# Gates on the logits, mixture rows as tokens, the causal softmax on 64-column tiles, and spare matmuls ahead of the last mixture, in one fused transformer kernel

## The edit

It has four parts.

1. **Gates on the logits.** The two best are found on the shifted logits (best: those equal to 0), not on the probabilities, and need no exponential for it; 15 operations in a chain are left of 22, and the exponential is asked for only ahead of the eleventh. In the last chunk ScalarE makes the exponential in place of GpSimd, with a small operation ahead that loads its table and one behind that loads Gelu's again.
2. **Mixture with tokens as rows.** `second_layer(f, i, banks)` makes one tile of 128 tokens by 8 experts by 64 channels, with the hidden layer as the stationary operand and 64x64 quadrants; it stands at steps 23, 25 and 27. VectorE adds the biases (`add_bias`, 512 elements), multiplies by the gates (`weigh`) and sums the eight parts and the residual (`add_parts`, 9 x 64 elements). Transposes of the gates, spreading, `result` and ScalarE's copy of a bank are gone. GpSimd writes the residual into the parts, tile by tile.
3. **Causal stage in fp32 on quadrants.** No halves: normed tokens are laid twice into `xs` by one multiply, transposed as fp32, and projected, scored and multiplied with V in 64x64 quadrants. `c_pv` has the queries as rows and 64 channels as columns, so `c_output` is gone; `c_add` adds two banks to the tokens. The order of keys is `C_ORDER`, wide tiles first. The second sample's transposes, projection and values are made within the first sample's steps. The products have four buffers in place of three. The routed layers' projection is in quadrants as well. The output and the router of the mixture use 64-column tiles.
4. **Spare matmuls.** In the last chunk 20 quadrant matmuls on 384 columns, whose result nobody reads, stand between `output` and the transposes.

```diff
+        C_ORDER = ((7, 8, 6, 0, 5, 4, 3, 2, 1), (8, 7, 0, 6, 5, 4, 3, 2, 1))
+            def c_project(b, u, bk):
+                pe.wait_ge(s("c_xt"), 3 * b + u + 1)
+                r = u % 2
+                for k in range(2):
+                    m = pe.matmul(ps[k * D:(k + 1) * D, bk * BANK:bk * BANK + CH], w_cm[r * D:(r + 1) * D, :],
+                                  x_t[r * D:(r + 1) * D, b * S + u * CH:b * S + (u + 1) * CH], start=True, stop=True)
+                m.then_inc(s("c_proj"), 1)
...
             def c_scores(n):
+                parts = [(0, 0, min(w // 2, BANK)), (1, min(w // 2, BANK), min(w, 2 * BANK))]
+                if w > 2 * BANK:
+                    parts.append((0, 2 * BANK, w))
+                for r, c0, c1 in parts:
+                    for k in range(2):
+                        x = x_t[r * D:(r + 1) * D, (b * J + j) * P + k * D:(b * J + j) * P + (k + 1) * D]
+                        pe.matmul(ps[k * D:(k + 1) * D, o + c0:o + c1], x, gc[b][r * D:(r + 1) * D, c0:c1],
+                                  start=True, stop=False, skip_group_check=True)
...
             def c_pv(n):
-                for r in range(2):
-                    k = (last + 1 - r) // 2
-                    m = pe.matmul(ps[r * D:(r + 1) * D, 6 * BANK:6 * BANK + k * P], vs[n % 3], pc_tiles[n % 3][:, r, 0:k, :],
-                                  start=(j == 0), stop=(j == J - 1), skip_group_check=True)
+                for q in c_queries(j):
+                    for r in range(2):
+                        o = (6 + r) * BANK + q * D
+                        for k in range(2):
+                            m = pe.matmul(ps[k * D:(k + 1) * D, o:o + D], pc[n % RC][r * D:(r + 1) * D, q * P + k * D:q * P + (k + 1) * D],
+                                          vs[n % RC][r * D:(r + 1) * D, :], start=first, stop=last, skip_group_check=True)
                 m.then_inc(s("c_pv"), 1)
...
+            for n in range(NCS):
+                if n + 2 < NCS:
+                    c_scores(n + 2)
+                c_pv(n)
+                if n < 3:
+                    transpose_group(pe, "c", 3 + n)
+                if n == 4:
+                    pe.wait_ge(s("c_text"), 1)
+                    c_project(1, 0, 4)
+                    c_project(1, 1, 5)
+                if n == 5:
+                    c_project(1, 2, 4)
+                    c_values(1, 0, 5)
+                if n == 6:
+                    c_values(1, 1, 4)
+                if n == NCS - 2:
+                    transposes_pe(pe, "d", 0)
...
+            def second_layer(f, i, banks):
+                pe.wait_ge(s("f_z"), ME // 2 * (f + 1))
                 for u in range(ME // 2):
                     for r in range(2):
+                        for k in range(2):
+                            o = banks[r] * BANK + u * D
+                            m = pe.matmul(ps[k * D:(k + 1) * D, o:o + D], ef[u][r * D:(r + 1) * D, i * P + k * D:i * P + (k + 1) * D],
+                                          w2_f[r * D:(r + 1) * D, u * D:(u + 1) * D], start=True, stop=True)
                 m.then_inc(s("f_y"), 1)
...
+                if i in F_SECOND_AT:
+                    n = F_SECOND_AT.index(i)
+                    if n == 0:
+                        pe.wait_ge(s("e_g"), (f + 1) * PAIRS + 4)
+                    else:
+                        pe.wait_ge(s("f_yb"), KT * f + n)
+                    second_layer(f, n, (X, Y))
...
             output(f, 2)
+            pe.wait_ge(s("e_sig"), STEPS)
+            for _ in range(5):
+                for r in range(2):
+                    for k in range(2):
+                        o = (4 + r) * BANK
+                        pe.matmul(ps[k * D:(k + 1) * D, o:o + CH], x_t[r * D:(r + 1) * D, k * D:(k + 1) * D],
+                                  g_ring[(UNITS - 1) % GR][r * D:(r + 1) * D, :], start=True, stop=True)
             chunk_transposes(f, 3)
             router(f, 4)
             first_layer(f, 0, (0, 1))
             first_layer(f, 1, (5, 2))
-            combine_transposes(f, 3)
...
-            second_layer(f, (6, 7))
-            result(f, 1)
+            second_layer(f, 0, (6, 7))
+            second_layer(f, 1, (3, 4))
+            second_layer(f, 2, (0, 1))
...
-                dve.wait_ge(s("f_exp"), f + 1)
...
+                chain(dve.scalar_tensor_tensor(out=g(ranked), in0=g(shifted), scalar=0.0, in1=rev, op0=ALU.is_equal, op1=ALU.mult))
...
+                dve.wait_ge(s("f_exp"), f + 1)
+                chain(dve.tensor_tensor(g(prob), g(expd), g(eq), ALU.mult))
+                chain(dve.reduce_sum(winv[:, t], g(prob), AX_X))
                 chain(dve.tensor_scalar(winv[:, t], winv[:, t], 1e-12, None, ALU.max))
                 chain(dve.reciprocal(winv[:, t], winv[:, t]))
+                dve.tensor_tensor(cc_flat[:, t, :], g(prob), bc(winv), ALU.mult).then_inc(s("f_cc"), 1)
...
+            def add_parts(f, i):
+                dve.reduce_sum(h[:, n, :], parts[i].rearrange("p e d -> p d e"), AX_X).then_inc(s("h5"), 1)
...
+            act.activation(small[:, 8:9], stat[:, 3, 0:1], ACT.Exp).then_inc(s("f_table"), 1)
+            act.wait_ge(s("f_logits"), K)
+            act.activation(gate[1][:, t, :], gate[0][:, t, :], ACT.Exp).then_inc(s("f_exp"), 1)
+            act.activation(small[:, 8:9], stat[:, 3, 0:1], ACT.Gelu).then_inc(s("f_table"), 1)
             for u in range(ME // 2):
                 hidden(f, u, (0, 1, 5, 2)[u])
```

More of the change, by code:

```diff
@@ L49 @@
 MASKED = -1e10
+BELOW = -1e30
 CH = 384
+KT = CH // P
 NCH = S // CH
@@ L342, in _ @@
                 pool.wait_ge(s("f_xn"), f + 1)
-                pool.tensor_tensor(h[:, t, :], h[:, t, :], x2[:, t, 0, :], ALU.add).then_inc(s("f_hx"), 1)
+                for i in range(KT):
+                    if f:
+                        pool.wait_ge(s("h5"), KT * (f - 1) + i + 1)
+                    n = t.start + i
+                    pool.tensor_tensor(parts[i][:, ME, :], h[:, n, :], x2[:, n, 0, :], ALU.add).then_inc(s("f_hx"), 1)
+                if f == K - 1:
+                    continue
                 pool.wait_ge(s("f_logits"), f + 1)
@@ new lines, in c_text @@
+            def c_text(n):
+                b = CSTEP[n][0]
+                if b == 0:
+                    pe.wait_ge(s("c_xt"), 2 * 3)
+                pe.wait_ge(s("c_exp"), n + 1)
+                for i, m0 in enumerate((n - 2, n)):
+                    for r in range(2):
+                        o = (4, 5)[r] * BANK + (P, 0)[r]
+                        for k in range(2):
+                            q = JI * P + k * D
+                            m = pe.matmul(ps[k * D:(k + 1) * D, o:o + D], pc[m0 % RC][r * D:(r + 1) * D, q:q + D],
+                                          vs[m0 % RC][r * D:(r + 1) * D, :], start=(i == 0), stop=(i == 1), skip_group_check=True)
+                m.then_inc(s("c_t"), 1)
@@ new lines, in c_pv @@
+                    c_text(n)
+                for q in c_queries(j):
+                    first = n % J == 0 and q == 0
+                    last = not any(q in c_queries(i) for i in C_ORDER[b][n % J + 1:])
+                    for r in range(2):
+                        o = (6 + r) * BANK + q * D
+                        for k in range(2):
+                            m = pe.matmul(ps[k * D:(k + 1) * D, o:o + D], pc[n % RC][r * D:(r + 1) * D, q * P + k * D:q * P + (k + 1) * D],
+                                          vs[n % RC][r * D:(r + 1) * D, :], start=first, stop=last, skip_group_check=True)
@@ L1086, in _ @@
             dve.wait_ge(s("h1"), 4)
-            for steps in ((0, 1), (3,), (4,), (6,)):
+            for steps in ((0, 1), (3,), (4,)):
                 for b in range(B):
@@ L1348, in _ @@
             gates(f)
[L1349 to L1353 removed]
+            for i in range(KT):
+                add_bias(f, i, ((6, 7), (3, 4), (0, 1))[i])
+                weigh(f, i)
+                add_parts(f, i)
         @block.scalar
@@ L1529, in arrays_of @@
     w2 = g["L1_ffn_w2"].reshape(ME // 2, P, D)
-    sel = np.zeros((P, ME * D), f)
-    for e in range(ME):
-        sel[[e, e + ME], e * D:(e + 1) * D] = 1
-    w_late = np.concatenate([*w2, sel], 1)
+    w_late = np.concatenate([*w2, row(np.moveaxis(b2.reshape(ME // 2, 2, D), 1, 0))], 1)
     ins = {
```

458 lines of the change are left out of this document (184 added, 274 removed).

## The computation

```python
h = prelu(((gamma * (q @ k.T)) @ v) @ Wo + bo)            # token mixing, 1024 x 1024
h = concat(h, embed(x_txt))                               # 128 text tokens
# causal attention: masked where key <= query is false, softmax over the QUERY axis
s = (q @ k.T - (1 - triu(1, k=1)) * 1e10) * scale;  h += softmax(s, axis=1) @ v
h += routed_ffn(layernorm(h))                             # 2 layers, 16 experts, 64 groups of 36 tokens
h += relu(concat_heads(sigmoid(q @ k.T * 8) @ v) @ Wo)    # 8 heads, no softmax
# mixture of 8 experts, the two best of a softmax over 8 logits
p = softmax(x @ router.T);  w, e = top_k(p, 2);  w = w / max(sum(w), 1e-12)
for e in range(8):  out += combine[:, e] * (gelu(x @ w1[e] + b1[e]) @ w2[e] + b2[e])
out += x        # x = layernorm(h); the result is h + out
```

## The kernel as it stood

| what | value |
|---|---|
| median of 3 runs | 561.86 us (558.94 to 562.1) |
| the profiled execution | 557.43 us |
| its span, first to last instruction | 555.6 us |
| its mean granted TensorE clock | 0.941 of full speed |
| busy: TensorE, VectorE, ScalarE, GpSimd | 500.9, 201.0, 248.4, 51.6 us |

### Its profile

How to read it: one execution, slowest core, us unless ns; L and a number is a source line. 1 busy time by engine, 2 the same in 40 slices (tenths; PEclk the granted TensorE clock), 3 DMA queues, 4 the chain that set the end, 5 groups by cost and what they waited for, 6 DMA issues and landing times.

```text
span 555.6 us, 12698 instructions
## 1 busy us (share of the span) xinstructions
PE 500.9 (90%) x5424; PEld 277.3 (50%) x5424; DVE 201.0 (36%) x480; ACT 248.4 (45%) x364; POOL 51.6 (9%) x37
## 2 busy tenths in 40 slices
PE   5999189979796999999999999999999999999735
PEld 3646176546584455654445444544454445444313
DVE  7774735683356422123122222222212321232232
ACT  4001344443323555565655564557455745565310
POOL 1000300021011000012000300040003000120030
PEclk9999598988787999999999999999999999999965
DMA  8933333000001000000000000000000000000000
GB/s 312 290 106 105 101 98 105 1 2 1 1 4 42 1 2 1 3 1 1 1 2 9 1 3 1 8 2 1 1 8 3 2 1 9 1 1 2 8 0 8
DMA packets 14645, 17.39 MB, mean 31 GB/s; under 512 B 4016, under 2 KB 12608, under 8 KB 14528
## 3 DMA queue, kind: packets, MB, share of 16 engines
q1 hardware_dynamic: 14528, 16.59, 10.0%
q0 software_dynamic: 64, 0.00, 0.0%
HBM read 16.00 MB, written 0.59 MB: 30 GB/s over the span
## 4 chain that ended last, share of the span: by engine, by line
PE 83%; DVE 10%; issue 2%; POOL 2%; ACT 2%; POOLq 1%; DMA 1%; SPq 0%; DVEq 0%; ACTq 0%
PE ps L758 26%; PE ps L777 25%; PE ps L519 3%; PE ps L596 2%; PE ps L352 2%; PE ps L353 2%; PE ps L437 2%; PE ps L834 2%; PE ps L730 2%; PE ps L826 2%; PE ps L683 2%; PE ps L721 2%; POOL stat L317 1%; PE ps L629 1%; PE ps L810 1%
## 5 line engine op out<-in xcount | busy, mean ns | idle before, releaser
L1440 ACT ACTIVATE big<-ps 128x768 f32<-128x768 f32 x216 | 175.1, 811 | 137.3 <-PE ps L758 136.0
L758 PE MATMUL ps<-big,x_t 64*64 64x384 f32 x1728 | 181.1, 488 | 0.3 <-DVE mid L1186 0.3
L777 PE MATMUL ps<-big,mid 64*64 64x384 f32 x1728 | 178.6, 482 | 0.0
L777 PEld LDWEIGHTS ps<-big,mid 64*64 64x64 f32 x1728 | 67.2, 133 | 71.7 <-issue 66.1
L758 PEld LDWEIGHTS ps<-big,x_t 64*64 64x64 f32 x1728 | 62.4, 133 | 53.7 <-issue 44.2
L317 POOL TENSOR_TENSOR stat<-stat 128x3 f32<-128x3 f32 (+2 forms) x13 | 16.3, 1257 | 437.5 <-DVE stat L383 437.5
L1180 DVE COPY big<-ps 128x384 f32<-128x384 f32 x24 | 13.4, 558 | 76.5 <-PE ps L721 76.5
L346 POOL TENSOR_TENSOR big<-small,big 128x24 f32<-128x24 f32 x6 | 25.0, 4166 | 35.0 <-DVE big L1239 35.0
L1402 ACT ACTIVATE mid<-ps,small 128x1152 f32<-128x1152 f32 (+7 forms) x18 | 16.0, 890 | 26.1 <-DVE small L1124 26.1
L437 PE MATMUL ps<-plain,halves 128*128 128x128 f32 x36 | 8.6, 409 | 16.2 <-DVE halves L397 15.6
L1286 DVE TENSOR_TENSOR big<-ps,big 128x384 f32<-128x384 f32 x24 | 13.1, 556 | 26.5 <-PE ps L826 26.5
(11 more groups left out here) (186 smaller groups left out, 540.7 us busy)
## 6 DMA issues: line engine op xcount, KB each, us to landing
big<-w_route SPq DMA_DIRECT2D x64, 128.0 KB, 2.1
mid<-gamma_t SPq DMA_DIRECT2D x8, 512.0 KB, 8.3
raw<-x_stack SPq DMA_DIRECT2D x4, 256.0 KB, 3.5
big<-w_factors SPq DMA_DIRECT2D x1, 832.0 KB, 15.0
out<-raw SPq DMA_DIRECT2D x6, 96.0 KB, 1.8
plain<-w_plain SPq DMA_DIRECT2D x1, 521.5 KB, 5.2
big<-w_stack SPq DMA_DIRECT2D x1, 292.0 KB, 3.1
big<-w_late SPq DMA_DIRECT2D x1, 256.0 KB, 2.8
```

The lines of the kernel that those rows point to most:

```text
L758: m = pe.matmul(ps[k * D:(k + 1) * D, o:o + CH], x, g_ring[u % GR][hd * D:(hd + 1) * D, :], start=True, stop=True)
L777: m = pe.matmul(ps[hd * D:(hd + 1) * D, o:o + CH], v, pe_ring[r * D:(r + 1) * D, n % RING, hd, :], start=first, stop=last, skip_group_chec ...
L1440: act.activation(pe_ring[:, n % RING, :, :], ps[:, o:o + 2 * BANK].rearrange("p (h t) -> p h t", h=2)[:, :, 0:CH], ACT.Tanh, scale=0.5 * f ...
```

## Forecast, written ahead of the run

TensorE's queue was taken to bound the mixture windows, with waits and serial work in the causal stage and tail. Gains of 23.7 + 8 + 10.5 = 42.2 us took 561.86 to 519.7, range 509 to 536.

## On the chip

The edit saved 9.0% of the run time.

The changed kernel takes 510.5 us (median of four runs, 509.5 to 511.9) against 561.98 beside it: a ratio of 0.9102, interval 0.9054 to 0.9150. Ratios and intervals in this document are of fast runs alone (a run such as the one of 570.17 us beside this kernel was in a slower state and is left out), so a ratio is not quite the quotient of two medians. The profiled execution has a span of 507.5 us where the kernel before had 555.6. So the gain in the traces is 48.1 us; the forecast had 42.2, and 519.7 for the median.

What follows compares the result with a forecast made beforehand.

Steps and rivals of the forecast that it cites:

- Mixture windows: Sigmoid-attention windows carrying a mixture: TensorE's queue 4.75 us shorter in each of five, 23.7 us in all.
- 0.020 us for a 64-column record: Price assumed for 64x64 quadrant matmuls in second layer and causal V products, between ends 0.0174 and 0.035.
- The halving of the two-tile price: Four quadrants may take half of two column tiles' 0.035 us a record, 0.0174, as quadrant weight loads run side by side.
- Causal stage: First scores at 71.3 to last product at 120.8: 39.5 us work, 7 waits, 3 half clock.
- the routed chunks and the second transposes: Causal softmax through the second image's norm: routed chunks 7.3 us earlier, norm net 0.8, together 8 us.
- Tail: Behind the attention's last step: end at 545.1 against 555.6, 10.5 us gained.
- the releaser: Tail: ScalarE's Gelus, ending at 534.7 behind the gates at 534.0, release the second layer.
- the bound: Tail: the sum's 64-element strided read costs 0 to 2.3 us in all; 0 was taken.
- The first: Rival: small quadrant records cost 0.0284 us each, windows 53.4 apart, gain 33, time 528.7; chance 0.24.
- The second: Rival: causal stage becomes the loss, V products at half clock or bound by record, 530 to 540; chance 0.11.
- The third: Rival: quadrants' loads and matmuls don't overlap, 0.067 us a record, slower than before at 587; chance 0.04.
- The fourth: Rival: tail doesn't pay, eaten by ScalarE's two table loads or the sum's strides, gain 38, 524; chance 0.10.

Runs made afterwards that it cites:

- by rows: Changed kernel with second-layer and causal V-product matmuls issued for one row half, then the other, not in turn: 516.88 us, ratio 0.9243.
- exponentials on GpSimd: Changed kernel with the last chunk's gate exponentials on GpSimd and no table loads around them: 511.76 us, one run.
- causal parts alone: Kernel before with only the causal stage in fp32 quadrants and the routed layers' projection changed: 545.88 us, ratio 0.9777.
- mixture alone: Kernel before with only the new mixture, gates, 64-column output and router, and spare matmuls: 525.28 us, ratio 0.9375.
- parts by dimension: Changed kernel with weighted parts laid by dimension, so the multiply writes with a stride and the sum reads neighbours: 509.72 us, ratio 0.9140.
- stride in PSUM: Changed kernel laid out by dimension from the bias add on, so only PSUM is read with a stride: 510.63 us, ratio 0.9099.
- without spares: Changed kernel without its 20 spare matmuls in the last chunk: 512.51 us, ratio 0.9186.
- bias add behind: Changed kernel with GpSimd's routed-layer output bias add after the norm's multiply, not beside it: 510.73 us, ratio 0.9145.
- sum of neighbours: Changed kernel with the sum reading nine neighbours, the wrong elements, in place of every 64th: 510.77 us, one run.
- first norm's multiply later: Changed kernel with GpSimd's bias add behind the norm's multiply and the first sample's multiply one causal step later: 508.87 us, ratio 0.9074.
- the three together: Changed kernel with stride in PSUM only, GpSimd's bias add behind the multiply, and first multiply one causal step later: 508.46 us, ratio 0.9059.
- second norm later: Changed kernel with the second norm's multiply one routed chunk later in VectorE's queue: 514.3 us, ratio 0.9166.

## Review

### Why the prediction came out as it did

The time lay in the range, near its lower end of 509, and 9.2 us below the forecast. 5.9 of these are in the gain (48.1 for 42.2): 2.65 in the windows, 0.5 up to the second transposes and 4.3 behind them, less 0.4 in the tail and 1.1 at the start. Most of the rest came from carrying over the distance of before's median from its profiled execution (4.4): after, the median is 1.0 above.

- **Mixture windows: the mechanism held, a price was too high.** I took 0.020 us for a 64-column record, within 0.0174 to 0.035; inside the windows it is near 0.016, just below that lower end. A second-layer tile costs 0.49 rather than 0.64, and the router 0.24 rather than 0.34. That is 0.45 + 0.1 a window, 2.7 in five, the whole difference between 23.7 and 26.35. The halving of the two-tile price was right in kind, and the run by rows shows both ends of it in one kernel. The Trainium skill (TensorEngine Tiling (Array Packing), section Instruction Overhead) gives each matmul some 60 cycles, 0.025 us by my estimate. Held against a record (an fp32 matmul has two), the trace agrees for the order by rows, 0.024, and not for four quadrants in turn. VectorE stayed behind the steps, as forecast: TensorE waits for it nowhere in the window.
- **Causal stage: the sum was right, its terms were not.** From first scores to last product it took 49.2 us (forecast 49.5). But TensorE waited 5.6 us where I had 7, and the lower clock cost 6.2 where I had 3 (10.56 busy at 0.58 is 4.4 lost, 4.60 at 0.62 is 1.8). The work itself came to 43.56 - 6.2 = 37.4 at full clock where I had 39.5, as records were cheaper. One wait of 3.06 was the longest; I had such a wait near the end, and missed that the first image's multiply also doubles beside GpSimd's add. That the sum agreed is in part luck: the same causal code took 46.7 us in two other profiles (the exponentials on GpSimd, and the causal parts alone), where the clock was 0.96 in place of 0.85 and TensorE waited 7.1 to 7.2. About 1.6 us are lost to the clock there (0.04 of 39.5 busy), so with the 3 that I had reckoned with the stage would take some 48, 1.4 less than my sum. Up to the routed chunks and the second transposes: 8.5 earlier, counted from the start of work, against 8.
- **Routed layers: the missing term.** Between the second transposes and the attention's first scores the kernel before took 39.9 us and this one 35.6. These 4.3 us are in no term of my sum. The change there is small (a projection in quadrants); what differs is the clock: 0.50 from 142.4 to 145.8 and 0.68 from 145 to 157 before, 1.00 after. By their busy times and clocks the two stretches, which overlap by 0.8 us, cost some 4.6 us, enough for the 4.3.

```profile
142.40:145.80 3.40, 3.17 (x18) 2.35 (x20) 0.54 (x2) 1.61 (x3) 0.00 (x0) 0.50 0.00 0
145.00:157.00 12.00, 10.65 (x153) 8.41 (x151) 1.37 (x3) 3.34 (x8) 0.00 (x0) 0.68 0.01 1
```

It is not a lasting gain of the change. The stage took, in the executions profiled (the first line has the code of before, the others that of the change):

| kernel | wait before the transposes | to the first scores | clock below 0.9 |
|---|---|---|---|
| before, mixture alone | 2.6 | 39.9, 40.0 | 3.4 and 6.9 us at 0.50 |
| change, parts by dimension, stride in PSUM | 1.4 | 35.5 to 35.6 | none to 156 |
| without spares, by rows | 1.4 | 36.7 | none to 156 |
| bias add behind | 0.2 | 36.7 | none to 156 |
| exponentials on GpSimd, causal parts alone | 1.4 | 37.2 | 3.4 us at 0.50 |
| sum of neighbours | 1.0 | 39.0 | 140 to 147 |
| first norm's multiply later, the three together | 0.2 | 39.0, 39.2 | 138 to 145 |
| second norm later | 1.4 | 41.4 | 140 to 150 |

  All of them have one more stretch at 0.50 just ahead of the first scores; in the three of 36.7 it is longer (10.2 to 10.3 us, 6.8 in the change). With the same wait of 1.4 us the clock stays up or falls, and it also falls behind a wait of 0.2. So my expectation that the length of this wait decides fell, and what does decide stays open; a wait longer than 1.4 in the changed kernel was not tried. What is shown is the size: up to 6 us in one stage, more than most edits above.

- **Tail: right in sum and in the releaser, two terms off.** 10.1 for 10.5. The Gelus release the second layer and the gates are ready just before, as forecast. Two terms were off against each other: I took the strided sum at no extra and it costs 0.37 a tile, 1.1 in all, half of the bound; and the first tile of the second layer took 0.77, not 1.3, because the clock was still up. The spares give 0.7 to 1.1 us, ScalarE's exponential 0.8. Of the stride the Trainium skill (SBUF — State Buffer, section Door 1) says that a crossing to a new 16-byte line is penalised; the runs agree in kind, for reads and for writes.
- **Rivals.** The first (0.0284 a record, windows 53.4 apart) fell in the change and is what the order by rows comes near, with windows of 52.6. The second (causal stage the loss) fell: that part alone gives 2.2%. The third (0.067 a record) is far from any row. The fourth (tail not paying) fell.

### What to carry to other kernels

When many short fp32 matmuls are cut into 64x64 quadrants, let consecutive ones take turns over all four; one half after the other costs half as much again. Price each of VectorE's strided operands in SBUF, and if a layout must be turned, turn it where PSUM is read. And where TensorE runs with gaps, give the forecast a term for the granted clock in both directions: it moved a stage by 6 us between executions of nearly the same code.

### What was new about the hardware

- Four quadrants in turn: 0.0155 us for a record of 64 columns, against 0.024 to 0.028 by halves of the rows, and 0.034 at the lower clock.
- A stride in VectorE's access: in SBUF 0.37 us more on 512 to 576 elements, read or written; in PSUM (64 elements apart) 0.
- VectorE beside GpSimd: the multiply of 1.36 takes 2.54 when GpSimd's add has begun 0.07 earlier, and 2.36 when it has begun 0.26 earlier (131.88, with the second norm later); a scaling of 0.25 that begins during the add takes 1.08 and ends with it. The add takes 1.40 in all of them. So VectorE loses nearly all the time that the add has still to run, and GpSimd none. The kernel with the three edits, timeline:

```profile
116.50 1.40 POOL L329 TENSOR_TENSOR raw<-raw,plain 128x576 f32<-128x576 f32 x1 [1.47 <-DVE xs L399]
116.87 1.08 DVE L1113 TENSOR_SCALAR mid<-mid,small 128x64 f32<-128x64 f32 x1
```

The Trainium skill (SBUF — State Buffer, section SBUF: two separate sides) tells of a pair of ports that VectorE and GpSimd share and that the one which starts first holds for its whole instruction, while the other waits; the trace agrees.
